# Row maxima of an attention kernel: two neighbouring PSUM banks reduced by one VectorE operation

## The chip, the core and the metric

The kernel runs on one core of a Trainium2 chip. The metric is the device time of one execution in microseconds. Engines in the profile: PE is TensorE (PEld its weight loads), DVE VectorE, ACT ScalarE, POOL GpSimd, SP the engine that issues the DMAs. L607 is line 607 of the kernel.

## What is computed

One transformer layer on 2048 tokens of width 128: a modulated layer norm, causal attention with 16 heads of width 64, rotary positions and a linear position bias, a residual, a second norm and a gated mixture of 8 experts. The change lies in the attention:

```python
q, k, v = jnp.split(jnp.einsum('bsd,dhf->bshf', x, w_qkv) + b_qkv, 3, axis=-1)
q = q * cos + _rotate_half(q) * sin
k = k * cos + _rotate_half(k) * sin
scores = jnp.einsum('bhqd,bhkd->bhqk', q, k) / jnp.sqrt(jnp.float32(f))
scores = jnp.where(causal == 0, -1000000000.0, scores + alibi[None])
weights = jax.nn.softmax(scores, axis=-1)
attn = jnp.einsum('bhqk,bhkd->bhqd', weights, v)
```

## The kernel before

**The attention, head by head.** A head is worked in 18 steps, one for each pair p of score strips (a strip is 128 keys by up to 512 queries). In each step TensorE scores the pair three steps ahead (L1198, L1201, into psA), ScalarE takes the exponential twice, to 16 bits and to 32 bits (L874, L875, both banks of a pair in one operation), GpSimd or VectorE forms the low part of it (`weights_low`, L481), and TensorE weighs the values with both parts (L1228 to L1232). Beside this run the row maxima of the next head (`max_bank` on TensorE, `reduce_bank` on VectorE) and the projection and rope of the head after the next two (L1150 to L1152, L583, L586, GpSimd's sum L1010, ScalarE's high part L862, VectorE's low part L597).

**The row maxima.** Before a head's exponentials the maximum of each query's scores is needed. TensorE computes the scores once more, with queries on the partitions, in 34 banks (`MAXES`, m = 0 to 33), up to 512 keys in each (L1174, and L1179 adds the causal mask). 28 banks hold one block of 128 queries by 512 keys, and 6 hold two smaller pieces. VectorE reduces each piece to one column of `mxp` [128, 16 query tiles, 4 key blocks] (L607). When all are done `maxima` reduces `mxp` to 16 columns (L612), TensorE turns them (L1185), `negate` makes a row of them (L618), a DMA puts it beside the queries, and the scores of that head can begin.

**The ring.** The maximum banks, the turn and the four projected blocks of a head share three banks of psB, bank 1 + k % 3 for the k-th of the 39 entries of `RING`. Two or three entries fall into each step (`RING_AT`): step 7 has banks m = 19 and 20, step 8 has 21 to 23, step 9 24 to 26, step 10 27 and 28, step 11 29 to 31 and the projection of block 0, step 12 32 and 33. Before TensorE writes an entry, `ring_free` waits until the entry three places before it is out of its bank; for a maximum that is the semaphore `s_red`, which `reduce_bank` raises by 1 at the end of each bank. VectorE waits for `s_mm`, which `max_bank` raises at the end of each bank. Each engine works strictly in the order in which its instructions stand.

**The start-up.** Head 0 has no head before it. Its maxima are computed three to a step (`firsts`) beside the projection of the values, in steps 7 to 16, and the last four (m = 30 to 33) in step 17, then those of head 1's first two steps; after that the slots of the 16 heads begin. The last part, from about 780 us on, is the output projection and the experts, with no maxima.

Of the kernel before, what the change touches and what calls it, by code (L numbers as in the profile page):

```python
# [10 lines left out]
ALU = mybir.AluOpType  # L11
# [67 lines left out]
NR = 3  # L79
# [4 lines left out]
for _p in range(NPAIR):  # L84
# [2 lines left out]
    RING_AT.append(list(range(len(RING), len(RING) + len(_new))))  # L87
    RING += _new
assert len(RING) % NR == 0 and NPAIR % NP == 0


def ring_before(k, projecting, projected):
# [44 lines left out]
def firsts(step):  # L137

    n = (step - MAX_FROM) * MAX_PER
    return FIRST[n:n + MAX_PER if step < STEPS - 1 else None] if step >= MAX_FROM else []  # L140
# [95 lines left out]
def wait(engine, semaphore, value):  # L236

    if value > 0:
        engine.wait_ge(semaphore, value)


def build(nc, x, c_col, wmod, cossin, ext, consts, wqk, bqk, wv, bv, wout, bout,
          wg, bg, w1, b1, w2, b2, out):
    ctx = ExitStack()
    with ctx:
# [219 lines left out]
        def index(h):  # L465

            return h.pair * 2 + h.par
# [16 lines left out]
        def ring(k):  # L484
            return psB[:, 1 + (k % NR), :]
# [18 lines left out]
        def _(dve):  # L504
# [92 lines left out]
                dve.tensor_tensor(qk_parts[g.par][:, 1, t], qk[:, t], qk_parts[g.par][:, 0, t],  # L597
                                  ALU.subtract).then_inc(s_lo, 1)

            def reduce_bank(g, k):  # L600
                m = RING[k][1]
                wait(dve, s_mm, g.count(NM, m + 1))
                if m == 0:

                    wait(dve, s_m, g.count(1, 0))
                for qt, k0, w, col, _ in MAXES[m]:
                    red = dve.tensor_reduce(mxp[:, qt, k0 // TB:k0 // TB + 1], ring(k)[:, col:col + w], AX.X, ALU.max)  # L607
                red.then_inc(s_red, 1)

            def maxima(g):  # L610
                wait(dve, s_red, g.count(NM, NM))
# [64 lines left out]
            def slot(h, attend, maximum, placing, projecting):  # L676
                for p in range(NPAIR):
                    if attend:
                        for b in range(NB - 1):
                            if BLOCK_END[b] // 2 + (not PARTED[BLOCK_END[b] // 2]) == p:  # L680
                                normalise(h, b)
                    for k in RING_AT[p] if index(h) or p >= AHEAD else ():
                        kind, n = RING[k]
                        if kind == "max" and maximum:
                            reduce_bank(h.plus(1), k)
                        elif kind == "turn" and maximum:
                            negate(h.plus(1), k)
                        elif kind == "proj" and projecting:
                            rope(h.plus(3), n, ring(k))
                    if maximum and p == MAX_TO - 1:  # L690
                        maxima(h.plus(1))
                    for j in (2 * (p + LOW_LEAD), 2 * (p + LOW_LEAD) + 1):
                        if attend and j < NS and low_by(h, j) == 0:
                            weights_low(dve, h, j)
                        elif maximum and j >= NS and low_by(h.plus(1), j - NS) == 0:
                            weights_low(dve, h.plus(1), j - NS)
                    for g, b in blocks_at(LOW_AT, p, h, projecting, attend and placing):
                        low_block(g, b)
                    if placing and not projecting and p == GATES_AT:
                        gates()  # L700
                    if not maximum and p in OUTPUT_AT:
                        output_weights(OUTPUT_AT.index(p))
                if attend:
                    normalise(h, NB - 1)
# [12 lines left out]
            for step in range(STEPS):  # L717
# [8 lines left out]
                                             ALU.subtract).then_inc(s_vcopy_v, 1)  # L726
                for g, b in at_step(FIRST_ROPE_AT, step):
                    rope(first, b, psB[:, (b + 2) % NB, :])
                for e in firsts(step):
                    reduce_bank(first, e)  # L730
            maxima(first)

            negate(first, RING.index(("turn", 0)))
            for p in range(AHEAD):
                for k in RING_AT[p]:
                    reduce_bank(first.plus(1), k)
            for j in (0, 1):
                if low_by(first, j) == 0:
                    weights_low(dve, first, j)
# [968 lines left out]
```

## Time and profile before

| | |
|---|---|
| median of 3 runs | 1053.55 us (1051.83 to 1054.58) |
| the profiled execution | 1052.14 us, its span 1050.3 us |
| attention with maxima beside it | from about 100 to 780 us |
| dearest group | low parts on GpSimd, L481: 468 operations, 551.7 us |
| reductions of the maximum banks, L607 | 640 operations, 347.8 us of VectorE |
| ScalarE's exponentials, L874 and L875 | 576 operations, 562.6 us |

A time in the profile is counted from the start of the span. Busy time tells how full an engine is, the waits which engine was late for which, and the chain of work which of these waits the end of the kernel depends on. Matmul records overlap one another, since the engine is pipelined, and so do records of VectorE by a little.

### The profile page before, as it was taken

How to read it: one execution, taken by the hardware profiler on the slowest of the kernel's cores; microseconds unless marked ns; L12 is line 12 of the kernel's file. 1: busy time of each engine (PE TensorE's matmuls, PEld its weight loads, DVE VectorE, ACT ScalarE, POOL GpSimd, SP SyncE). 2: the span in 40 equal slices, each digit the busy share in tenths (PEclk: the TensorE clock that was granted, in tenths of full speed). 3: DMA queues.
4: the chain of work that ended last, by engine and by line, in shares of the span. 5: the costliest groups of instructions: out<-in, count | busy, mean ns of one | idle time of the engine just before them, and what ended most of it. 6: DMA issues, size and time to landing. Idle time of an engine off the chain costs nothing.

```text
span 1050.3 us, 26710 instructions
## 1 busy us (share of the span) xinstructions
PE 1001.6 (95%) x10372; PEld 788.4 (75%) x10372; DVE 911.0 (87%) x1544; ACT 790.9 (75%) x992; POOL 744.0 (71%) x623
## 2 busy tenths in 40 slices
PE   4798999999999999999999999999999989999997
PEld 2465787877778877787877778787887857878776
DVE  7795999999999999999999999997857668888887
ACT  4575777877777787877778777877788678878885
POOL 3686898989889898989989899898878680000000
PEclk9996999999999999999999999999999999999999
DMA  8498162634537153453715445272830533134100
GB/s 216 167 278 178 30 151 43 137 85 84 125 59 152 41 129 94 75 129 66 141 48 121 107 62 141 55 137 50 216 124 29 212 90 73 26 66 67 24 11 11
DMA packets 141072, 106.37 MB, mean 101 GB/s; under 512 B 112361, under 2 KB 116978, under 8 KB 140178
## 3 DMA queue, kind: packets, MB, share of 16 engines
q1 hardware_dynamic: 140946, 104.67, 42.8%
q8 instruction: 82, 1.34, 0.5%
q14 instruction: 44, 0.36, 0.1%
HBM read 36.28 MB, written 17.89 MB: 52 GB/s over the span
## 4 chain that ended last, share of the span: by engine, by line
PE 39%; POOL 31%; issue 19%; DVE 7%; ACT 3%; DMA 1%; POOLq 0%; SPq 0%; DVEq 0%; ACTq 0%
POOL prob_lo L481 26%; PE psB L1174 5%; PE psA L1198 4%; PE psA L1201 4%; POOL qk L1010 4%; PE psA L1410 3%; PE psB L1426 3%; PE psB L1428 3%; PE psA L1412 3%; PE psA L1411 3%; PE psB L1427 3%; PE psB L1228 2%; DVE mxp L607 2%; PE psB L1230 2%; PE psB L1232 2%
## 5 line engine op out<-in xcount | busy, mean ns | idle before, releaser
L481 POOL TENSOR_TENSOR prob_lo<-prob,prob_hi 128x512 f16<-128x512 f32 x468 | 551.7, 1202 | 63.7 <-ACT prob L875 59.5
L874 ACT ACTIVATE prob_hi<-psA 128x1024 f16<-128x1024 f32 (+1 forms) x288 | 281.7, 978 | 153.9 <-PE psA L1201 83.8
L607 DVE TENSOR_REDUCE mxp<-psB 128x1 f32<-128x512 f32 (+3 forms) x640 | 347.8, 600 | 23.2 <-PE psB L1179 11.3
L875 ACT ACTIVATE prob<-psA 128x1024 f32<-128x1024 f32 (+1 forms) x288 | 280.9, 975 | 0.0
L1198 PE MATMUL psA<-Qx,Kx 69*128 69x512 f32 (+3 forms) x640 | 240.8, 381 | 2.7 <-ACT prob L875 1.9
L1228 PEld LDWEIGHTS psB<-v,prob_hi 128*128 128x128 f16 x2176 | 200.2, 96 | 57.5 <-issue 27.7
L1228 PE MATMUL psB<-v,prob_hi 128*128 128x65 f16 x2176 | 234.2, 193 | 8.2 <-POOL prob_lo L481 6.5
L1230 PE MATMUL psB<-v,prob_hi 128*128 128x64 f16 x2176 | 233.1, 195 | 0.0
L1232 PE MATMUL psB<-v,prob_lo 128*128 128x65 f16 x2176 | 231.5, 191 | 0.0
L1201 PE MATMUL psA<-Ql,Kl 128*128 128x512 f32 (+3 forms) x640 | 230.0, 369 | 0.0
L1174 PE MATMUL psB<-Kx,Qx 68*128 68x512 f32 (+3 forms) x640 | 207.1, 413 | 2.1 <-DVE mxp L607 0.6
L1232 PEld LDWEIGHTS psB<-v,prob_lo 128*128 128x128 f16 x2176 | 203.0, 99 | 0.0
L1230 PEld LDWEIGHTS psB<-v,prob_hi 128*128 128x128 f16 x2176 | 202.3, 97 | 0.0
L1201 PEld LDWEIGHTS psA<-Ql,Kl 128*128 128x128 f32 x640 | 123.2, 193 | 18.3
L1198 PEld LDWEIGHTS psA<-Qx,Kx 69*128 69x128 f32 x640 | 122.5, 191 | 18.5 <-ACT prob L875 2.3
L1174 PEld LDWEIGHTS psB<-Kx,Qx 68*128 68x128 f32 x640 | 105.3, 193 | 29.0 <-DVE mxp L607 27.2
L481 DVE TENSOR_TENSOR prob_lo<-prob,prob_hi 128x512 f16<-128x512 f32 (+1 forms) x108 | 104.6, 982 | 20.2 <-ACT prob L875 17.8
L967 ACT ACTIVATE qk_parts<-psA,b_sb 128x512 fp32r<-128x512 f32 x128 | 87.9, 689 | 25.5 <-PE psB L1428 25.5
L1010 POOL TENSOR_TENSOR qk<-qk,rope_sin 128x512 f32<-128x512 f32 x56 | 90.7, 1620 | 23.1 <-DVE rope_sin L586 21.5
L794 DVE TENSOR_TENSOR qk_parts<-prob,qk_parts 128x512 fp32r<-128x512 f32 x128 | 86.0, 702 | 12.0 <-ACT qk_parts L967 10.9
L586 DVE SCALAR_TENSOR_TENSOR rope_sin<-psB,bqk_sb,cs 64x512 f32<-64x512 f32 x112 | 84.0, 750 | 3.6
L961 ACT ACTIVATE prob<-psA,b_sb 128x512 f32<-128x512 f32 x96 | 66.2, 689 | 5.4 <-PE psA L1412 5.4
(188 smaller groups left out, 1442.1 us busy)
## 6 DMA issues: line engine op xcount, KB each, us to landing
Kl<-qk_parts SPq DMA_DIRECT2D x128, 128.0 KB, 2.9
Ql<-qk_parts SPq DMA_DIRECT2D x64, 192.0 KB, 3.3
Kx<-qk_parts SPq DMA_DIRECT2D x64, 128.0 KB
v<-v_scratch SPq DMA_DIRECT2D x32, 256.0 KB, 5.7
att_scratch<-att SPq DMA_DIRECT2D x14, 512.0 KB, 4.2
Qx<-qk_parts SPq DMA_DIRECT2D x32, 192.0 KB
v_scratch<-prob_hi SPq DMA_DIRECT2D x16, 256.0 KB, 2.5
v_scratch<-prob_lo SPq DMA_DIRECT2D x16, 256.0 KB, 2.7
```

What stands on the lines that cost most here:

```text
L481: engine.tensor_tensor(strip(prob_lo, h, j), prob[:, j % (2 * NP), c0:c1], strip(prob_hi, h, j), ALU.subtract).then_inc(s_pl[low_by(h, j)], 1)
L607: red = dve.tensor_reduce(mxp[:, qt, k0 // TB:k0 // TB + 1], ring(k)[:, col:col + w], AX.X, ALU.max)
L874: act.activation(prob_hi[:, 2 * n:2 * n + 2, :].rearrange("p a b -> p (a b)")[:, c0:c1], scores, ACT.Exp)
L875: act.activation(prob[:, 2 * (p % NP):2 * (p % NP) + 2, :].rearrange("p a b -> p (a b)")[:, c0:c1], scores, ACT.Exp).then_inc(s_exp, 1)
L967: act.activation(hidden(qk_hi, q), unit_bank(q), ACT.Relu, bias=b1_sb[:, q % NQ:q % NQ + 1]).then_inc(s_hh, 1)
L1010: pool.tensor_tensor(qk[:, t], qk[:, t], rope_sin[:, b % 2, :], ALU.add).then_inc(s_qk, 1)
L1174: mm = pe.matmul(ring(k)[:, col:col + w], Qx[0:KA, g.par, qt * P:(qt + 1) * P], Kx[0:KA, g.par, k0:k0 + w], start=first, stop=True, skip_g ...
L1198: pe.matmul(o, Kx[0:KM, h.par, k], Qx[0:KM, h.par, q0:q0 + w], start=first, stop=False, skip_group_check=True)
L1201: mm = pe.matmul(o, Kl[:, h.par, k], Ql[:, h.par, q0:q0 + w], start=False, stop=True, skip_group_check=True)
L1228: pe.matmul(o, hi, v[:, 0:VW], start=(kt == 0 and t == 0), stop=False, skip_group_check=True)
L1230: pe.matmul(o[:, 0:DH], hi, v[:, VW:VW + DH], start=False, stop=False, skip_group_check=True)
L1232: mm = pe.matmul(o, lo, v[:, 0:VW], start=False, stop=(kt == TPB * b + min(t, 2)), skip_group_check=True)
```

## The change

`reductions()` goes through the 34 banks of a head and pairs bank m with bank m + 1 where both lie side by side in the ring without a wrap, fall into the same step, hold one whole block each, and write neighbouring places of `mxp` (the next key block, or the same key block of the next query tile). `reduce_banks` takes the place of `reduce_bank`: for such a pair it waits until both banks have been written, reduces 128 x 2 x 512 to 128 x 2 by one operation and then raises `s_red` by 2. The pairs are (3,4), (9,10), (16,17), (19,20), (21,22), (24,25), (27,28) and (30,31); all other banks are reduced as before. Within a step the maxima come first and then the turn or the projection, as in the ring's order before. TensorE's code isn't touched.

```diff
--- before.py
+++ after.py
@@ -87,6 +87,24 @@
     RING_AT.append(list(range(len(RING), len(RING) + len(_new))))
     RING += _new
 assert len(RING) % NR == 0 and NPAIR % NP == 0
+
+
+
+
+def reductions():
+    m = 0
+    while m < NM:
+        n, step = 1, 0
+        if m + 1 < NM and (m + 1) % NR and any({m, m + 1} <= set(entries) for entries in RING_AT) and \
+                len(MAXES[m]) == len(MAXES[m + 1]) == 1:
+            (qt, k0, _, _, _), (next_qt, next_k0, _, _, _) = MAXES[m][0], MAXES[m + 1][0]
+            step = (next_qt - qt) * NB + (next_k0 - k0) // TB
+            n = 2 if step in (1, NB) else 1
+        yield m, n, step
+        m += n
+
+
+REDUCTIONS = list(reductions())
 
 
 def ring_before(k, projecting, projected):
@@ -597,15 +615,25 @@
                 dve.tensor_tensor(qk_parts[g.par][:, 1, t], qk[:, t], qk_parts[g.par][:, 0, t],
                                   ALU.subtract).then_inc(s_lo, 1)
 
-            def reduce_bank(g, k):
-                m = RING[k][1]
-                wait(dve, s_mm, g.count(NM, m + 1))
-                if m == 0:
-
-                    wait(dve, s_m, g.count(1, 0))
-                for qt, k0, w, col, _ in MAXES[m]:
-                    red = dve.tensor_reduce(mxp[:, qt, k0 // TB:k0 // TB + 1], ring(k)[:, col:col + w], AX.X, ALU.max)
-                red.then_inc(s_red, 1)
+            def reduce_banks(g, entries):
+
+                at = {RING[k][1]: k for k in entries if RING[k][0] == "max"}
+                for m, n, step in REDUCTIONS:
+                    if m not in at:
+                        continue
+                    bank = 1 + at[m] % NR
+                    wait(dve, s_mm, g.count(NM, m + n))
+                    if m == 0:
+                        wait(dve, s_m, g.count(1, 0))
+                    if n > 1:
+                        qt, k0, _, _, _ = MAXES[m][0]
+                        kb = k0 // TB
+                        to = mxp[:, qt:qt + n, kb] if step == NB else mxp[:, qt, kb:kb + n]
+                        red = dve.tensor_reduce(to, psB[:, bank:bank + n, :], AX.X, ALU.max)
+                    else:
+                        for qt, k0, w, col, _ in MAXES[m]:
+                            red = dve.tensor_reduce(mxp[:, qt, k0 // TB:k0 // TB + 1], psB[:, bank, col:col + w], AX.X, ALU.max)
+                    red.then_inc(s_red, n)
 
             def maxima(g):
                 wait(dve, s_red, g.count(NM, NM))
@@ -679,11 +707,11 @@
                         for b in range(NB - 1):
                             if BLOCK_END[b] // 2 + (not PARTED[BLOCK_END[b] // 2]) == p:
                                 normalise(h, b)
-                    for k in RING_AT[p] if index(h) or p >= AHEAD else ():
+                    if maximum and (index(h) or p >= AHEAD):
+                        reduce_banks(h.plus(1), RING_AT[p])
+                    for k in RING_AT[p]:
                         kind, n = RING[k]
-                        if kind == "max" and maximum:
-                            reduce_bank(h.plus(1), k)
-                        elif kind == "turn" and maximum:
+                        if kind == "turn" and maximum:
                             negate(h.plus(1), k)
                         elif kind == "proj" and projecting:
                             rope(h.plus(3), n, ring(k))
@@ -726,14 +754,12 @@
                                              ALU.subtract).then_inc(s_vcopy_v, 1)
                 for g, b in at_step(FIRST_ROPE_AT, step):
                     rope(first, b, psB[:, (b + 2) % NB, :])
-                for e in firsts(step):
-                    reduce_bank(first, e)
+                reduce_banks(first, firsts(step))
             maxima(first)
 
             negate(first, RING.index(("turn", 0)))
             for p in range(AHEAD):
-                for k in RING_AT[p]:
-                    reduce_bank(first.plus(1), k)
+                reduce_banks(first.plus(1), RING_AT[p])
             for j in (0, 1):
                 if low_by(first, j) == 0:
                     weights_low(dve, first, j)
```

## Rows read from the trace of the kernel before

**Rows 1.** The page's parts 1 and 4: busy time by engine; the chain by engine.

```profile
PE 1001.6 (95%) x10372; PEld 788.4 (75%) x10372; DVE 911.0 (87%) x1544; ACT 790.9 (75%) x992; POOL 744.0 (71%) x623
...
PE 39%; POOL 31%; issue 19%; DVE 7%; ACT 3%; DMA 1%; POOLq 0%; SPq 0%; DVEq 0%; ACTq 0%
```

**Rows 2.** Table by stages, one head: span and busy us of each engine.

```profile
420.00:465.00 45.00, 44.52 (x566) 35.62 (x563) 42.36 (x72) 35.10 (x41) 41.09 (x36) 1.00 0.46 91
```

**Rows 3.** Waits from 100 to 780: engine, for whom: us, times, longest.

```profile
PEld psB L1174 <- DVE mxp L607: 18.4, 69, 0.4
...
DVE qk L583 <- PE psB L1152: 11.4, 26, 0.7
```

**Rows 4.** Chain from 430 to 466: start us, us, what.

```profile
438.06 0.78 PE psB L1174 x3
...
440.54 0.86 PE psB L1174 x3
...
443.35 1.03 POOL prob_lo L481
```

**Rows 5.** Groups of VectorE by shape: count, busy us, mean ns, idle before.

```profile
L607 DVE TENSOR_REDUCE mxp<-psB 128x1 f32<-128x512 f32 x448 | 283.8, 680 | 12.9 <-PE psB L1174 11.1 <-PE psB L1179 1.6
...
L612 DVE TENSOR_REDUCE mx<-mxp 128x16 f32<-128x64 f32 x16 | 3.5, 220 | 0.5
...
L710 DVE TENSOR_REDUCE vscale<-psB 128x1 f32<-128x1024 f32 x1 | 1.2, 1224 | 3.1 <-PE psB L1279 3.1
```

**Rows 6.** Timeline of VectorE, steps 7 to 11: start us, us, operation.

```profile
437.00 1.28 DVE L607 TENSOR_REDUCE mxp<-psB 128x1 f32<-128x512 f32 x2
...
438.96 1.87 DVE L607 TENSOR_REDUCE mxp<-psB 128x1 f32<-128x512 f32 x3
...
442.29 1.87 DVE L607 TENSOR_REDUCE mxp<-psB 128x1 f32<-128x512 f32 x3
...
444.63 3.07 DVE L607 TENSOR_REDUCE mxp<-psB 128x1 f32<-128x512 f32 x5
```

**Rows 7.** Timeline of TensorE's weight loads (and bank 27 and 28's matmuls) there.

```profile
437.88 0.30 PEld L1174 LDWEIGHTS psB<-Kx,Qx 68*128 68x128 f32 x2
438.33 0.19 PEld L1174 LDWEIGHTS psB<-Kx,Qx 68*128 68x128 f32 x1 [0.16 <-DVE mxp L607]
...
440.89 0.19 PEld L1174 LDWEIGHTS psB<-Kx,Qx 68*128 68x128 f32 x1 [0.24 <-DVE mxp L607]
...
443.09 0.19 PEld L1174 LDWEIGHTS psB<-Kx,Qx 68*128 68x128 f32 x1
443.62 0.19 PEld L1174 LDWEIGHTS psB<-Kx,Qx 68*128 68x128 f32 x1 [0.34 <-DVE mxp L607]
...
445.24 0.31 PEld L1174 LDWEIGHTS psB<-Kx,Qx 68*128 68x128 f32 x2
445.96 0.19 PEld L1174 LDWEIGHTS psB<-Kx,Qx 68*128 68x128 f32 x1 [0.41 <-DVE mxp L607]
...
443.12 1.00 PE L1174 MATMUL psB<-Kx,Qx 68*128 68x512 f32 x2
```

**Rows 8.** Chain from 50 to 110, the start-up: start us, us, what.

```profile
82.40 2.50 DVE mxp L607 x4
...
94.24 1.28 ACT L874
```

**Rows 9.** Timeline of TensorE in the start-up, banks 27 to 32.

```profile
81.73 0.63 PE L1174 MATMUL psB<-Kx,Qx 68*128 68x512 f32 x1
...
82.16 0.63 PE L1174 MATMUL psB<-Kx,Qx 68*128 68x512 f32 x1
...
83.15 0.80 PE L1174 MATMUL psB<-Kx,Qx 68*128 68x512 f32 x1
...
84.94 0.80 PE L1174 MATMUL psB<-Kx,Qx 68*128 68x384 f32 x2 [0.27 <-DVE mxp L607]
```

**Rows 10.** Table by stages, start-up; the seventh number is the granted clock.

```profile
81.00:101.40 20.40, 17.07 (x54) 11.53 (x53) 10.43 (x21) 8.44 (x10) 11.44 (x10) 0.50 0.87 177
```

## The prediction, made before the change was run

> **What bounds the kernel now.** I read the page first: TensorE is busy for 95% of the span and VectorE for 87%, but the chain that ended last is TensorE 39%, GpSimd 31% and VectorE only 7% [rows 1]. Then the table by stages: in one head of attention (45 us) TensorE is busy 44.5 us, VectorE 42.4 and GpSimd 41.1 [rows 2]. Three engines are near their limit, so busy time decides nothing, and I went to the waits. In the attention TensorE's weight loads for a maximum bank (L1174) waited for VectorE's reductions 69 times, for 18.4 us in all, never above 0.4 us; and VectorE's rope (L583) waited 26 times for TensorE, 11.4 us [rows 3]. So VectorE is late for TensorE in one part of a head and early in another. The chain over one head shows which of these counts: it runs through the three maximum banks of step 8 (0.78 us) and of step 9 (0.86 us) on TensorE and at 443.35 goes over to GpSimd's low parts; no reduction of VectorE stands on it [rows 4]. The chain over the start-up is another matter: there the reductions themselves are on it (2.50 us for four from 82.40), and from them it leads to the first exponentials at 94.24 [rows 8].
>
> **What the change removes.** Of the 34 maximum banks of a head, eight pairs are merged: (3,4), (9,10), (16,17), (19,20), (21,22), (24,25), (27,28), (30,31). That is 128 operations fewer in 16 heads. A 128x512 reduction takes 0.680 us [rows 5], but the records overlap: two of them take 1.28 us from the first start to the last end, so the second costs 0.60 [rows 6]. The merged form isn't in the trace. The nearest row is the reduction of 1024 columns out of two banks, 1.22 us [rows 5]. That it writes two results instead of one should cost nearly nothing: the reduction of 64 values to 16 results takes 0.220 us [rows 5]. If the engine goes on 0.08 us ahead of the record's end, as it does now (0.68 less 0.60), a pair costs 1.14 instead of 1.20. The saving is 0.05 to 0.06 us by pace and at most 0.14 by durations (2 x 0.68 less 1.22); I take 0.055, since the pace is what the rows of back-to-back reductions show. That is 128 x 0.055 = 7 us of VectorE's work. Should two results break the stream of 1024, the saving is nothing, or a loss of up to some 0.1 a pair.
>
> The Trainium skill gives a larger saving: its page "VectorE: DVE Perf Modes", in the section on the TRN2 errata, puts 120 cycles of fixed cost on an operation that reads PSUM, and "Advanced Engine Details and Errata", section "The Read-Write Bubble", advises larger tiles and one instruction over several PSUM banks. By that estimate a merge saves 0.125 us, 16 us of VectorE's work in all; the rows show less than half of it, because consecutive records overlap.
>
> **What it adds.** Two waits. VectorE doesn't start on the first bank until TensorE has written the second (0.24 us later at full clock), and TensorE gets both banks back only when the long operation has ended: the first one 1.22 instead of 0.68 us after its start, 0.54 us later; the second 0.06 earlier. Behind the waiting reduction on VectorE lie the third bank of the step, the low strips (L481), the low blocks (L597) and the rope; GpSimd and TensorE wait for these. The ring has three banks, and a step takes two or three. The page "PSUM — Partial Sum Buffer" of the Trainium skill, in its summary of rules, says to evacuate PSUM promptly; that is the rule against this change, and which of the two weighs more is what the next two parts work out from rows.
>
> **One head, worked through at 435 to 446 us.** A weight load starts 0.05 us after the reduction that it waits for: the pair (19,20) ends at 438.28 and bank 23 is loaded at 438.33 [rows 6, 7]. After such a load the matmul ends 0.50 later (bank 28: 443.62 to 443.12 + 1.00 [rows 7]), and the next of a group some 0.24 after it (three take 0.78 [rows 4]).
> Step 8: VectorE comes to (19,20) 0.06 early, out of (16,17), at 436.94, and the merged one ends at 438.16. Bank 22 was loaded at 437.98 [rows 7] and now at 438.21; bank 23 follows by pace. The group of step 8 ends 0.10 to 0.11 later than before, on TensorE's part of the chain.
> Step 9: bank 26 waited for the reduction of bank 23 (load at 440.89) [rows 7]. VectorE is now 0.17 early there (three merges), so the load moves to 440.71, and the group ends 0.03 after its old time: 0.11 late, less 0.08 that had been lost there already. This 0.03 goes on into the chain.
> Step 10: the merged (24,25) starts 0.18 early, at 442.11 for 442.29, and ends at 443.33. Bank 27 moves from 443.09 to 443.38, but bank 28, which had waited until 443.62, needs no further wait: the group ends at 444.12 as before [rows 6, 7]. The chain has left TensorE by then in any case.
> Step 11: the merged (27,28) runs from 444.39 to 445.61. Bank 30 moves from 445.36 to 445.66, bank 31 no longer waits until 445.96, and the group ends 0.06 early [rows 6, 7]. VectorE reaches the rope of block 0 some 0.04 early, and what it has gained is gone a step later, where it waits for TensorE's projection anyway [rows 3].
> So most of what VectorE saves pays for the coarser release. Bank waits that stay single (5 for 2) don't change, and the pairs (3,4), (9,10) and (16,17) are asked for late enough. Per head: 0.03 us on the chain. The maxima of 15 heads are taken beside the attention of the head before, and in the last of these VectorE has no rope or low blocks left and lags less, so 14 count: +0.4 us. Bounds: -0.06 a head (all of step 11's gain counts, step 8's loss doesn't) to +0.11 (step 8's loss is never taken back), that is -0.8 to +1.5 us.
>
> **The start-up.** The maxima of head 0 have no attention beside them. Until 81 us the coarser release in groups like 18, (19,20) costs some 0.2 and the shorter work gives most of it back, as in step 8 and 9: +0.06. Then TensorE and VectorE work in lockstep, with TensorE at half its clock (granted 0.50, 1.2 GHz, from 81 to 101.4) [rows 9, 10]. Bank 28 ends at 82.79; the merged (27,28) runs from 82.83 to 84.05 where bank 27 alone was begun at 82.40 [rows 8, 9]. Bank 30 is loaded at 84.10 instead of 83.15 and ends 0.80 later, at 84.90; bank 31 follows by 0.43, at 85.33 (81.73 to 82.16 is that pace) [rows 9]. The merged (30,31) runs 85.37 to 86.59, and bank 32 starts at 86.64 instead of 84.94 [rows 9]. That is 1.7 us, on the chain, with nothing beside it: the row maxima, the turn, the scores and the exponentials all follow [rows 8]. Bounds: the clock. If it comes back at the same moment, the 1.7 us of matmuls pushed behind that run at 0.24 instead of 0.43 us each, which returns 0.75 and leaves 0.95; if its return is put off by more than the delay, each microsecond more costs half of itself, and with 1.7 more than that some 2.6 us. I take 1.7.
>
> **Sum.** +0.4 + 1.7 = +2.1 us. The profiled execution took 1052.14 us, so 1054.2 for it; it lies 1.4 below the median of the runs, 1053.55, and on the median the sum gives 1055.6. The measurement tells about 0.3%, 3.2 us, from no change, so this is no measurable change, on the slow side.
>
> **Rivals.**
> A. VectorE is the real limit of steps 7 to 12, and what it saves comes out of the time. For it: the 69 waits [rows 3] and VectorE's 94% in a head [rows 2]. Against it: the chain has no reduction in it [rows 4]. Six pairs a head lie in that stretch; at 0.055 to 0.14 us each, and 14 heads, it is 4.6 to 11.8 us, say 8, less the start-up's 1.7: 1047. With the 0.125 us of the Trainium skill's "VectorE: DVE Perf Modes" the gain would be 10.5 us before the start-up, an estimate inside the same case.
> B. The ring is too short for pairs (slower). The delays of banks 22 (0.11), 27 (0.29) and 30 (0.18) are not given back, because VectorE isn't early: 0.58 us a head, 14 heads, 8.1 us, and the start-up: 1063.4. It decides from a merged operation of some 1.3 us; at 1.22 step 10 comes out exactly even, and every 0.05 more adds up over four merges to 0.2 a head. For it: the waits are where the pairs are [rows 3, 7]. Against it: the 1.22 us row.
> C. The clock at the start: the longer lockstep keeps TensorE at 1.2 GHz for one more stretch in which the weighting has begun and TensorE is never idle; half of 3 us or so on top of the forecast: 1057 to 1058.
> D. The merge has no effect because it is hardly ever taken: 8 pairs of 34 banks are in the list, so this falls away.
>
> **How the numbers follow.** Forecast 0.66, A 0.11, B 0.13, C 0.10. The forecast lies within 0.3% but for the upper end of its bounds (0.05). A gives faster by over 0.3% in 0.10 and C slower in half of its 0.10. So faster 0.10, same 0.67, slower 0.23. The range of 8 in 10 goes from the mild end of A (1053.55 - 4.6 + 1.7 = 1050.6) to the near part of B: 1050.6 to 1061.
>
> **What would show it.** Merged reductions x128 at 1.22 us, 512 reductions in all on that line. Start-up: bank 32 near 86.6 instead of 84.94, and the first exponentials 1.8 us after 94.24; if not, the lockstep step is wrong. A head, from its bank 0 to the next head's, takes as long as before to 0.1 us; 0.3 less would speak for A, 0.6 more for B. Waits of TensorE for reductions should move from the third bank of a step to the first or second, with about the same sum. The clock's return, now at 101.4, tells C.

## The result and the profile after

The changed kernel took 1058.86 us in the median of 8 runs (1056.57 to 1061.22), the kernel before 1054.68 in 8 runs taken beside it (1051.8 to 1055.91): a ratio of 1.0042, with a 95% interval of 1.0028 to 1.0057. It is slower by 0.4%. That is inside the prediction's range, and a little more than the 0.3% within which it called a result no change; the interval begins just below 0.3%, so the excess over that line isn't clear. The profiled execution took 1057.41 us, its span is 1055.6 against 1050.3.

The page, parts 1 and 4, to be held against [rows 1]:

```profile
PE 997.6 (95%) x10372; PEld 789.7 (75%) x10372; DVE 917.9 (87%) x1416; ACT 791.2 (75%) x992; POOL 739.9 (70%) x623
...
PE 47%; POOL 24%; issue 16%; DVE 8%; ACT 2%; DMA 1%; SPq 1%; POOLq 0%; DVEq 0%; ACTq 0%
```

VectorE has 128 instructions fewer and is busy 7 us longer. A *low block* is the 128x512 operation that makes the low part of a block of queries or keys (L597 before, L615 now), a *low strip* the one that makes the low part of the exponentials (L481, now L499). The groups of VectorE by shape tell where the time went (count, busy us, mean ns, idle before):

```profile
L632 DVE TENSOR_REDUCE mxp<-psB 128x2 f32<-128x1024 f32 x128 | 155.6, 1215 | 5.4 <-PE psB L1200 2.3 <-PE psB L1205 1.8
L635 DVE TENSOR_REDUCE mxp<-psB 128x1 f32<-128x512 f32 x192 | 127.0, 682 | 15.0 <-PE psB L1200 12.3 <-PE psB L1205 1.6
...
L615 DVE TENSOR_TENSOR qk_parts<-qk,qk_parts 128x512 fp32r<-128x512 f32 x56 | 84.0, 1500 | 0.0
```

The merged reduction takes 1.215 us, as the 1.22 us row of [rows 5] had it. The busy time of the reductions of whole banks stays about the same, 282.6 us (155.6 and 127.0) for 283.8, since records that overlap are counted once. The low blocks, which the change doesn't touch, went from 70.0 us in the kernel before (its row: x56, mean 1250 ns) to 84.0. Of these 14 us, 11.1 fall on one block a head, that of step 12, which changes places with an operation of GpSimd (last section) and hardly costs anything, as shown below; 1.7 fall on the blocks of steps 6 and 8, which take up what the reductions ahead of them save; the rest is the start-up's.

The waits between 100 and 780 us, against the 18.4 us in 69 waits of [rows 3]:

```profile
PEld psB L1200 <- DVE mxp L632: 10.6, 41, 0.5
...
PE psB L1200 <- DVE mxp L632: 3.1, 14, 0.4
...
PEld psB L1200 <- DVE mxp L635: 2.5, 15, 0.2
```

TensorE's weight loads wait less, 13.1 us in 56 waits. But weight loads overlap with matmuls in the timelines, and now the matmuls wait too, 3.1 us that weren't in this list before.

Where the 5.3 us of span come from is read from bank 0 of heads 0, 2 and 14 in the timeline of TensorE (start us, us), first in the kernel before, then in the changed one:

```profile
52.43 0.40 PE L1174 MATMUL psB<-Kx,Qx 68*128 68x512 f32 x1
...
143.77 0.47 PE L1174 MATMUL psB<-Kx,Qx 68*128 68x512 f32 x1
...
691.33 0.47 PE L1174 MATMUL psB<-Kx,Qx 68*128 68x512 f32 x1
```

```profile
51.72 0.39 PE L1200 MATMUL psB<-Kx,Qx 68*128 68x512 f32 x1
...
145.20 0.48 PE L1200 MATMUL psB<-Kx,Qx 68*128 68x512 f32 x1
...
696.55 0.48 PE L1200 MATMUL psB<-Kx,Qx 68*128 68x512 f32 x1
```

Up to bank 0 of head 0 it is 0.7 us faster, in a part that the change doesn't touch; there the granted clock was 0.50 from 40.0 to 43.4 us in the kernel before and 1.00 in the changed one. From there to head 2 it takes 93.48 instead of 91.34 us, +2.1: the start-up and one head. The twelve heads from 2 to 14 take 551.35 instead of 547.56, +3.8, or 45.95 instead of 45.63 each. Behind that less than 0.1 us is left. The heads of one kernel lie within 0.07 us of their mean (one head of the changed kernel is 0.15 above it, and e11 below has two kinds), at a granted clock of 1.00, so the mean of twelve in one execution tells 0.05 us a head apart; all experiments below are read by it. The start-up can't be read so finely: from bank 0 of head 0 to that of head 2, the executions whose start-up has no merges took between 90.95 and 92.81 us.

**Where a head loses 0.32 us.** I laid the head that begins at 466.95 over the one of the kernel before that begins at 463.21. Up to bank 21 nothing differs by more than 0.02 us on TensorE, GpSimd and ScalarE. Then the third bank of step 8 comes 0.16 late, that of step 9 0.09, the second of step 10 0.15; VectorE begins the rope of block 0 0.25 late, and at the end of the head all engines are 0.30 late. VectorE's timeline over steps 6 to 9 in the changed kernel:

```profile
485.05 1.39 DVE L615 TENSOR_TENSOR qk_parts<-qk,qk_parts 128x512 fp32r<-128x512 f32 x1
486.36 1.21 DVE L632 TENSOR_REDUCE mxp<-psB 128x2 f32<-128x1024 f32 x1
487.50 0.89 DVE L499 TENSOR_TENSOR prob_lo<-prob,prob_hi 128x512 f16<-128x512 f32 x1
488.31 1.21 DVE L632 TENSOR_REDUCE mxp<-psB 128x2 f32<-128x1024 f32 x1
489.44 0.67 DVE L635 TENSOR_REDUCE mxp<-psB 128x1 f32<-128x512 f32 x1
490.04 1.66 DVE L615 TENSOR_TENSOR qk_parts<-qk,qk_parts 128x512 fp32r<-128x512 f32 x1
491.62 1.21 DVE L632 TENSOR_REDUCE mxp<-psB 128x2 f32<-128x1024 f32 x1
```

and the same steps before:

```profile
481.38 1.32 DVE L597 TENSOR_TENSOR qk_parts<-qk,qk_parts 128x512 fp32r<-128x512 f32 x1
482.63 1.28 DVE L607 TENSOR_REDUCE mxp<-psB 128x1 f32<-128x512 f32 x2
483.83 0.82 DVE L481 TENSOR_TENSOR prob_lo<-prob,prob_hi 128x512 f16<-128x512 f32 x1
484.57 1.87 DVE L607 TENSOR_REDUCE mxp<-psB 128x1 f32<-128x512 f32 x3
486.37 1.61 DVE L597 TENSOR_TENSOR qk_parts<-qk,qk_parts 128x512 fp32r<-128x512 f32 x1
487.90 1.27 DVE L607 TENSOR_REDUCE mxp<-psB 128x1 f32<-128x512 f32 x2
```

Counted from bank 0, the first low block starts at 18.10 instead of 18.17 and ends at 19.49 as before; the low strip starts at 20.55 instead of 20.62 and ends at 21.44 as before; the second low block starts at 23.09 instead of 23.16 and ends at 24.75 instead of 24.77. Each merge's 0.07 us (488.31 to 489.44 is 1.13 for what cost 1.20) is gone at the next of these. GpSimd shows what they wait for; its low part of that moment:

```profile
490.00 1.16 POOL L499 TENSOR_TENSOR prob_lo<-prob,prob_hi 128x512 f16<-128x512 f32 x1
```

It ends at 491.16 and the low block 0.54 later. That distance is 0.54 or 0.55 us in all twelve heads, for the low blocks of steps 6 and 8 and for this low strip, in the kernel before, in the changed one and in e7 below, though they were started at different times. The Trainium skill has the rule, in "SBUF — State Buffer", section "Who interferes with whom": a VectorE instruction with two inputs in SBUF contends with a GpSimd instruction that reads SBUF, and the order of issue decides which one blocks the other. The trace agrees with the 0.55 us above, and `e7_short_18` below tests it. The reductions, which read PSUM, don't take part: one of 512 columns takes 0.67 to 0.69 us whether GpSimd is at work or not.

TensorE's weight loads in steps 10 and 11, to be held against [rows 7]:

```profile
492.89 0.30 PEld L1200 LDWEIGHTS psB<-Kx,Qx 68*128 68x128 f32 x2 [0.32 <-DVE mxp L632]
...
494.75 0.19 PEld L1200 LDWEIGHTS psB<-Kx,Qx 68*128 68x128 f32 x1
495.16 0.30 PEld L1200 LDWEIGHTS psB<-Kx,Qx 68*128 68x128 f32 x2 [0.23 <-DVE mxp L632]
```

In step 10 the two banks now wait for one operation, from 491.62 to 492.83. In the kernel before, [rows 6], VectorE began bank 24 at nearly the same distance from bank 0 (24.73 us; now 24.67) and gave it back after 0.68 us instead of 1.21.

**How the lateness becomes the head's.** At the end of the maxima stands TensorE's turn of them, first before, then in the changed kernel:

```profile
497.38 0.27 PE L1185 MATMUL psB<-eye,mx 128*16 128x128 f32 x1
```

```profile
501.37 0.27 PE L1211 MATMUL psB<-eye,mx 128*16 128x128 f32 x1
```

It comes 34.17 and 34.42 us after bank 0, and the next head begins 11.44 and 11.50 us behind it. This last distance is 11.43 to 11.51 us in every one of the twelve heads of all fourteen kernels here. So a head is as late as its turn, to 0.08 us. It also settles a rival: in ten of the twelve heads of the changed kernel the low block of step 12 takes 1.8 instead of 0.68 us, and `negate` behind it comes 1.1 us later than in the other two. These ten take 11.50 us behind the turn, the other two 11.45; so this costs 0.05 us at the most, and in e4, e5 and e6, where all twelve heads have it, 0.01 to 0.02.

### The profile page after: what moved, and what is told of

The parts are those of the page before. It is cut to its first block, busy times and chain, and to the rows that moved or that the text cites. A ratio compares the mean times of both kernels' runs of the same rounds, so it can differ in the third digit from the quotient of the medians.

```text
span 1055.6 us, 26710 instructions
## 1 busy us (share of the span) xinstructions
PE 997.6 (95%) x10372; PEld 789.7 (75%) x10372; DVE 917.9 (87%) x1416; ACT 791.2 (75%) x992; POOL 739.9 (70%) x623
## 4 chain that ended last, share of the span: by engine, by line
PE 47%; POOL 24%; issue 16%; DVE 8%; ACT 2%; DMA 1%; SPq 1%; POOLq 0%; DVEq 0%; ACTq 0%
POOL prob_lo L499 19%; PE psB L1200 8%; PE psA L1224 5%; PE psA L1227 5%; POOL qk L1036 3%; PE psB L1254 3%; PE psB L1256 3%; PE psA L1436 3%; PE psB L1258 3%; PE psB L1452 3%; PE psA L1437 2%; PE psB L1454 2%; PE psA L1438 2%; PE psB L1453 2%; DVE mxp L632 2%
## 5 line engine op out<-in xcount | busy, mean ns | idle before, releaser
L499 POOL TENSOR_TENSOR prob_lo<-prob,prob_hi 128x512 f16<-128x512 f32 x468 | 552.6, 1205 | 71.2 <-ACT prob L901 67.6
L635 DVE TENSOR_REDUCE mxp<-psB 128x1 f32<-128x512 f32 (+3 forms) x384 | 193.5, 548 | 25.9 <-PE psB L1200 12.3
L1200 PE MATMUL psB<-Kx,Qx 68*128 68x512 f32 (+3 forms) x640 | 201.7, 410 | 7.9 <-DVE mxp L632 7.2
L632 DVE TENSOR_REDUCE mxp<-psB 128x2 f32<-128x1024 f32 x128 | 155.6, 1215 | 5.4 <-PE psB L1200 2.3
L1200 PEld LDWEIGHTS psB<-Kx,Qx 68*128 68x128 f32 x640 | 103.2, 192 | 26.1 <-DVE mxp L632 17.1
L499 DVE TENSOR_TENSOR prob_lo<-prob,prob_hi 128x512 f16<-128x512 f32 (+1 forms) x108 | 103.5, 972 | 19.8 <-ACT prob L901 17.4
L1036 POOL TENSOR_TENSOR qk<-qk,rope_sin 128x512 f32<-128x512 f32 x56 | 85.8, 1531 | 25.0 <-DVE rope_sin L604 24.7
```

What stands on the lines that cost most here:

```text
L499: engine.tensor_tensor(strip(prob_lo, h, j), prob[:, j % (2 * NP), c0:c1], strip(prob_hi, h, j), ALU.subtract).then_inc(s_pl[low_by(h, j)], 1)
L632: red = dve.tensor_reduce(to, psB[:, bank:bank + n, :], AX.X, ALU.max)
L635: red = dve.tensor_reduce(mxp[:, qt, k0 // TB:k0 // TB + 1], psB[:, bank, col:col + w], AX.X, ALU.max)
L1036: pool.tensor_tensor(qk[:, t], qk[:, t], rope_sin[:, b % 2, :], ALU.add).then_inc(s_qk, 1)
L1200: mm = pe.matmul(ring(k)[:, col:col + w], Qx[0:KA, g.par, qt * P:(qt + 1) * P], Kx[0:KA, g.par, k0:k0 + w], start=first, stop=True, skip_g ...
```

## The experiments

Theory T: the coarser release costs where TensorE stands close behind VectorE, which is from bank 19 on; what (19,20) costs is lost again in step 10, so that the head's loss is made by (24,25), (27,28) and (30,31), and the time saved is swallowed on the way. The rivals: each pair costs its share; the merged operation itself is the trouble; it is the wait for the second bank. "A head" is the time from bank 0 of head 2 to bank 0 of head 14, by twelve. Of the experiments e1, e9 and e12 were run 12 times each, the others once, so that only their heads are compared, not their whole time.

| kernel | a head, us | against 45.63 |
|---|---|---|
| before / the change | 45.63 / 45.95 | +0.32 |
| e1, slots only | 45.92 | +0.29 |
| e2, the first five pairs | 45.62 | -0.01 |
| e3, only (24,25) | 45.77 | +0.14 |
| e4, only (27,28) and (30,31) | 45.97 | +0.34 |
| e5, two operations, given back together | 46.09 | +0.46 |
| e6, two operations, the wait alone | 45.81 | +0.18 |
| e7, 0.27 us less ahead of the low block | 45.64 | +0.01 |
| e8, 0.27 us less behind it | 45.37 | -0.26 |
| e9, low blocks earlier | 45.30 | -0.33 |
| e10, e9 with the pairs | 45.40 | -0.23 |
| e11, third low block to step 7 | 47.78 | +2.15 |
| e12, start-up only | 45.63 | 0.00 |

**Start-up or slots.** `e1_slots_only` merges in the slots alone, `e12_start_only` in the start-up alone:

```diff
-            def reduce_banks(g, entries):
+            def reduce_banks(g, entries, pairs=(3, 9, 16, 19, 21, 24, 27, 30)):
...
-                for m, n, step in REDUCTIONS:
+                for m, n, step in (r for m, n, step in REDUCTIONS
+                                   for r in ([(m, n, step)] if n == 1 or m in pairs else [(m, 1, 0), (m + 1, 1, 0)])):
...
-                reduce_banks(first, firsts(step))
+                reduce_banks(first, firsts(step), ())
...
-                reduce_banks(first.plus(1), RING_AT[p])
+                reduce_banks(first.plus(1), RING_AT[p], ())
```

(e12 has the two tuples exchanged.)

> The change with all its pairs, but not in the start-up: the maxima of head 0 and the first six banks of head 1 are reduced one by one. Theory T (the loss has two places: the start-up's lockstep, 1.8 us once, and 0.30 us in every head of the slots): from bank 0 of head 0 to bank 0 of head 1 it takes 35.6 us as before the change, not 36.7; a head in the slots takes 45.94 us as with the change, and the ratio to the kernel before is near 1.003 to 1.004. Rival R1 (the heads' loss is carried over from a late start and not made anew in each): with the start-up as before, a head takes 45.63 and the ratio is 1.000.

> The change in the start-up alone (the maxima of head 0 and the first six banks of head 1); in the slots each bank is reduced by itself as in the kernel before. Theory T (the start-up's lockstep costs 1.2 to 1.8 us once, and a head in the slots is as before): from bank 0 of head 0 to bank 0 of head 1 it takes 36.7 us or so instead of 35.1 to 36.0, a head takes 45.63 us, and the ratio is near 1.0015, which the rounds can hardly tell from 1. Rival R10 (the start-up is hidden behind the placing of operands by DMA): bank 0 of head 1 is late, but bank 0 of head 2 isn't, and the ratio is 1.000.

e1: a ratio of 1.0030 (1.0011 to 1.0049), 45.92 us a head, and 35.05 us from bank 0 of head 0 to that of head 1, where the change has 36.75 (51.72 to 88.47) and the kernel before 35.64. R1 falls: the loss is made anew in each head. e12: 1.0024 (1.0009 to 1.0040), 45.63 us a head, and 37.96 us (52.14 to 90.10), more than expected; bank 0 of head 2 is as late, so nothing hides it, and R10 falls. The two parts add up to the change within their intervals. The lockstep in e12, TensorE's timeline:

```profile
81.79 1.48 PE L1201 MATMUL psB<-Kx,Qx 68*128 68x512 f32 x3
84.23 1.22 PE L1201 MATMUL psB<-Kx,Qx 68*128 68x512 f32 x2 [0.96 <-DVE mxp L633]
86.97 0.80 PE L1201 MATMUL psB<-Kx,Qx 68*128 68x384 f32 x2 [1.38 <-DVE mxp L633]
```

From bank 27 to bank 32 it takes 5.18 us, 81.79 to 86.97, where [rows 9] have 3.21; the forecast was 4.91 (81.73 to 86.64). In the changed kernel's own execution the clock was full until 83.0 us, and it takes 4.61, against 2.98 in e1, where the clock falls at the same point. The clock adds its part. These are the table's stages of half clock in the changed kernel and in e12, against 20.4 us in [rows 10] (the seventh number is the granted clock):

```profile
83.00:103.40 20.40, 15.95 (x76) 11.41 (x75) 8.08 (x15) 8.02 (x10) 10.18 (x10) 0.50 0.81 159
```

```profile
80.40:104.30 23.90, 18.50 (x71) 12.84 (x72) 10.65 (x18) 9.32 (x11) 12.44 (x11) 0.50 0.81 167
```

The stretch ends 2 and 3 us later than in the kernel before, into the weighting of head 0. But its length also differs where the start-up is the kernel's before: 17.1 us in e1, and 23.9 in e2. Counted from bank 0 of head 0, the clock comes back after 51.7 to 52.1 us in all four executions that hold both banks in the start-up or wait for them (the change, e5, e6, e12), and of the ten others after 48.2 to 49.0 in seven and after 51.3 to 51.9 in three. So a later return is likelier with the merges, and not shown to be their doing.

The moment at which the clock falls has to be matched too. In the kernel before, e2, e3 and e12 it falls 28.0 to 28.5 us after bank 0 of head 0, in the change, e1, e4, e5, e6 and e9 to e11 after 30.8 to 31.4. In the first group bank 0 of head 1 comes after 35.64 to 35.96 us, and after 37.96 in e12; in the second after 35.05 to 35.16, and after 36.75 and 36.91 with the change and e5. So the pairs cost the start-up 2.0 to 2.3 us in the one and 1.6 to 1.9 in the other. e6, which waits for both banks but gives each back by itself, takes 35.59, 0.4 to 0.5 more than its group: here too the common release costs most.

**Which pairs.** The same edit with other tuples, none in the start-up: `pairs=(3, 9, 16, 19, 21)` in e2, `(24,)` in e3, `(27, 30)` in e4.

> Only the pairs (3,4), (9,10), (16,17), (19,20) and (21,22), in the slots alone. Theory T (the loss that lasts is made in step 10 and later; what (19,20) costs in step 8, 0.16 us, is lost again in step 10, where TensorE waits for VectorE anyway): a head takes 45.63 us, within 0.03, though the third bank of step 8 is 0.16 late. Rival R2 (each late release adds up): half of the change's loss or more, 45.8 us.

> Only the pair (24,25), in the slots alone. Theory T: bank 27 waits 0.5 us longer, bank 28 ends 0.15 late, and a head takes 45.75 to 45.80 us, since this pair alone makes the 0.14 that TensorE is behind after step 11. Rival R2: an eighth of the loss, 45.67. Rival R3 (the loss comes from the late row maxima alone, and step 10 is made good): 45.63.

> Only the pairs (27,28) and (30,31), in the slots alone. Theory T: VectorE reaches the rope of block 0 some 0.25 us late, the row maxima end 0.25 late, TensorE's turn of them waits for that, and a head takes 45.85 to 45.94 us: nearly the whole loss of the change. Rival R2: a quarter of the loss, 45.71. Rival R3' (only TensorE's delay at bank 30 counts, not VectorE's maxima): 45.63 to 45.8.

The three measured 45.62, 45.77 and 45.97: the first two are inside what theory T gave, the third is 0.03 above it, and R2, R3 and R3' are all missed. That e2 costs nothing, although the third bank of its step 8 is 0.16 late, as with the change, rules out that pairs add up; the lateness is 0.09 in step 9 and gone after bank 28, which waits for VectorE in any case. e3 makes the 0.14, through bank 27's wait; weight loads of step 10 in e3:

```profile
490.11 0.30 PEld L1201 LDWEIGHTS psB<-Kx,Qx 68*128 68x128 f32 x2 [0.39 <-DVE mxp L633]
```

e4 alone costs as much as all eight pairs. The two delays, 0.14 and 0.34, don't add up, and the traces show where the first is lost: bank 30 can't be loaded before (27,28) is done, which is 28.25 us after bank 0 in e4 and 28.16 with the change (in the kernel before it is loaded at 27.77), so that TensorE waits there in any case, and (30,31) has to wait for bank 31.

**Operation, release or wait.**

```diff
-                        red = dve.tensor_reduce(to, psB[:, bank:bank + n, :], AX.X, ALU.max)
+                        for i in range(n):
+                            red = dve.tensor_reduce(to[:, i:i + 1], psB[:, bank + i, :], AX.X, ALU.max)
```

is e5_held; e6_wait_only has

```diff
-                        red = dve.tensor_reduce(to, psB[:, bank:bank + n, :], AX.X, ALU.max)
+                        dve.tensor_reduce(to[:, 0:1], psB[:, bank, :], AX.X, ALU.max).then_inc(s_red, 1)
+                        red = dve.tensor_reduce(to[:, 1:2], psB[:, bank + 1, :], AX.X, ALU.max)
...
-                    red.then_inc(s_red, n)
+                    red.then_inc(s_red, 1)
```

> The change's waits and releases without its merged operation: for each of the eight pairs VectorE waits for both banks, reduces them by two operations of 512, and gives both back after the second. Theory T (the loss is the coarser release; the shorter operation gives back only some 0.06 us at each of the last pairs): a head takes 46.0 to 46.1 us, some 0.1 more than with the change (45.94). Rival R4 (the loss comes from the merged operation itself, such as its reading two banks at once or its two results): back to 45.63.

> As e5_held, but each bank is given back at the end of its own operation: only the wait for the second bank ahead of the first reduction is left of the change. Theory T (the release costs, the wait hardly does, since VectorE lags 0.4 to 1.8 us behind TensorE at all pairs but (30,31)): 45.63 to 45.72 us a head. Rival R5 (the wait for the second bank is what costs): 45.8 to 45.95.

e5: 46.09 us, in the range of T. The merged operation isn't the trouble; it gives back 0.15 us a head of what the handling in pairs costs, 0.46. e6 was a miss: 45.81, where T gave at most 45.72 and R5 at least 45.80. In e6 no bank of TensorE up to 31 is late by more than 0.04. Its loss is one wait, at bank 30. The timeline of VectorE there, and of TensorE:

```profile
495.70 0.68 DVE L636 TENSOR_REDUCE mxp<-psB 128x1 f32<-128x512 f32 x1
496.45 0.69 DVE L632 TENSOR_REDUCE mxp<-psB 128x1 f32<-128x512 f32 x1
497.06 0.68 DVE L633 TENSOR_REDUCE mxp<-psB 128x1 f32<-128x512 f32 x1
```

```profile
495.48 0.86 PE L1201 MATMUL psB<-Kx,Qx 68*128 68x512 f32 x2
496.18 0.23 PE L1206 MATMUL psB<-maskq,eye 128*128 128x128 bf16 x1
```

Bank 29's reduction ends at 496.38, and bank 30's could have followed at 496.30. It waits for bank 31, which is a bank of the diagonal: it is written only when the causal mask has been added, and that matmul's record ends at 496.41. The reduction starts at 496.45, so 0.15 us late: 0.11 of waiting and 0.04 from the release to the start. T had taken this wait for hardly anything. The change has it too: its bank 31, mask included, ends 29.02 us after bank 0, 0.09 later than before, and its merged operation, which could have followed bank 29's at 28.94, starts at 29.13, 0.11 behind that end (495.29 + 0.60 = 495.89 could have been, 496.08 it is).

**What VectorE's time is worth, and where.** The kernel before, with less of the maximum taken at bank 18 (e7) or at bank 24 (e8):

```diff
                 for qt, k0, w, col, _ in MAXES[m]:
+                    if m == 18 and w == 3 * P:
+                        w, col = P, col + 2 * P
```

```diff
                 for qt, k0, w, col, _ in MAXES[m]:
+                    if m == 24:
+                        w = w // 2
```

> The kernel before, with 128 instead of 384 columns reduced in the first piece of bank 18, so 0.27 us less work for VectorE just ahead of its low block in step 6; this leaves 256 keys of 128 queries out of the maximum. Theory T (what VectorE gains is swallowed by the next operation that reads two tensors in SBUF, because that one waits for GpSimd's low part to end): the low block (18.17 to 19.50 us after bank 0) starts 0.27 early and ends at 19.50 as before, and the reduction of bank 19 and the head (45.63) don't move. Rival R6 (the low block takes its time wherever it starts): it ends 0.27 early and bank 19 is reduced 0.27 early.

> The kernel before, with 256 instead of 512 columns reduced of bank 24, so 0.27 us less work for VectorE just behind the low block of step 8 and ahead of banks 27 to 31; this leaves 256 keys of 128 queries out of the maximum. Theory T (VectorE's time is worth something between that low block and the row maxima, and only there): TensorE's waits at banks 28 and 31 shrink and a head gets shorter by 0.15 to 0.27 us, to 45.36 to 45.48. Rival R7 (TensorE or GpSimd sets the head, and VectorE's time is worth nothing anywhere): 45.63.

e7: 45.64. VectorE's timeline, in a head that begins at 462.61:

```profile
480.52 1.60 DVE L597 TENSOR_TENSOR qk_parts<-qk,qk_parts 128x512 fp32r<-128x512 f32 x1
482.04 1.27 DVE L609 TENSOR_REDUCE mxp<-psB 128x1 f32<-128x512 f32 x2
```

The low block starts 17.91 us after bank 0 instead of 18.17 and ends at 19.51 instead of 19.50. The 0.27 us turned into its duration, 1.60 for 1.32. e8: 45.37, the largest gain that T gave. The same 0.27 us, behind the low block, come out of the head's time almost whole, and from bank 29 on everything is 0.25 to 0.27 us earlier. (A shorter reduction of bank 24 also gives back every bank behind it earlier; e8 doesn't part the two.) So VectorE does set the pace, from the low block of step 8 to the row maxima, although no reduction of it stands on the chain of [rows 4].

**A version that beats both.** If that stretch is what counts, the low block of 1.6 us should not lie in it.

```diff
-LOW_AT = [NPAIR + p for p in (5, 6, 8, 12)]
+LOW_AT = [NPAIR + p for p in (3, 5, 6, 12)]
```

is e9; e10 has the eight pairs in the slots besides; e11 has (5, 6, 7, 12).

> The kernel before (no merged operation), with VectorE's first three low blocks taken in steps 3, 5 and 6 instead of 5, 6 and 8, so that none lies behind bank 23; ScalarE's high parts that they need are done by then. Theory T (VectorE's time between bank 24 and the row maxima is worth its full length until TensorE or GpSimd sets the pace, as 0.27 us less there gave 0.26): the low block of 1.6 us leaves that stretch, TensorE's waits at banks 26, 28 and 31 go, and a head takes 45.1 to 45.4 us, a ratio of 0.993 to 0.997. Rival R8 (the same work, moved earlier, makes banks 14 to 18 late and gives it all back): 45.6 us or more.

> As e9_low_early, with the change's eight pairs in the slots alone. Theory T (the coarser release costs where VectorE sets the pace or TensorE stands close behind it): with VectorE early at banks 24 to 31 the merges cost less than the 0.30 us that they cost before, 0.0 to 0.15 us over e9_low_early. Rival R9 (they cost the same 0.30 us wherever the low blocks lie): e9_low_early plus 0.30.

> The kernel before with the third low block alone moved, from step 8 to step 7. Theory T: it now lies ahead of banks 21 to 23, still in the stretch in which VectorE lags, and the sum of its work up to bank 31 is unchanged, so a head takes 45.5 to 45.8 us. Rival R8: later banks 24 and 25 (asked for 0.7 and 0.2 us after their release now) cost more than that, 46.0.

e9: 1049.4 us in the median of 12 runs beside 1053.14 of the kernel before, a ratio of 0.9963 (0.9949 to 0.9977); 45.30 us a head. It is faster than both kernels. VectorE's timeline in a head that begins at 460.11:

```profile
470.72 0.90 DVE L597 TENSOR_TENSOR qk_parts<-qk,qk_parts 128x512 fp32r<-128x512 f32 x1
...
481.47 3.86 DVE L607 TENSOR_REDUCE mxp<-psB 128x1 f32<-128x512 f32 x6
485.80 0.18 DVE L627 RECIPROCAL rden<-psB 128x4 f32<-128x4 f32 x1 [0.47 <-PE psB L1232]
```

The first low block now takes 0.90 in step 3, where VectorE had been idle for 0.57, and steps 8 and 9 are six reductions without a gap; then VectorE waits for TensorE, and of 1.6 us taken out 0.33 are won. TensorE's waits at banks 28 and 31 are gone, that at bank 26 is still 0.18. e10 costs 0.10 more than e9, inside T's 0.15, and by another way: (19,20) makes step 8 late by 0.18, and step 10, which no longer absorbs it, is 0.17 late.

e11 missed by far, 47.78 against 46.0 as the worst that was named. The weight loads of its step 9:

```profile
504.07 0.19 PEld L1174 LDWEIGHTS psB<-Kx,Qx 68*128 68x128 f32 x1 [0.85 <-DVE mxp L607]
504.67 0.19 PEld L1174 LDWEIGHTS psB<-Kx,Qx 68*128 68x128 f32 x1 [0.41 <-DVE mxp L607]
505.27 0.19 PEld L1174 LDWEIGHTS psB<-Kx,Qx 68*128 68x128 f32 x1 [0.41 <-DVE mxp L607]
```

Ahead of banks 21 to 23 the low block delays all three banks of step 9, and TensorE's loads wait 1.7 us in one step. Five of the twelve heads then take 46.9 us and seven 48.4. The table by stages parts them, a head of each kind and a stretch in the longer one (the seventh number is the granted clock):

```profile
480.40:527.20 46.80, 45.22 (x576) 36.08 (x573) 43.10 (x73) 35.15 (x42) 41.69 (x36) 1.00 0.44 96
527.30:575.60 48.30, 46.72 (x577) 37.29 (x574) 43.21 (x73) 35.19 (x42) 41.74 (x36) 0.96 0.44 88
552.90:556.30 3.40, 3.40 (x35) 2.74 (x35) 1.54 (x5) 1.94 (x2) 1.52 (x3) 0.50 0.00 0
```

Up to the three banks of step 9 the two heads differ by no more than 0.05 us; in both TensorE is idle for 0.7 us ahead of bank 24. Behind that step TensorE's granted clock falls to 0.50 (1.2 GHz) for 3.4 us in each of the seven longer heads, and stays at 1.00 in the five others. So the wait itself costs 1.3 us a head, and the half clock 1.5 where it comes, 0.9 in the mean. What decides whether it comes isn't shown.

## Why the prediction came out as it did

The range held the time and the forecast had the sign, but the likeliest case, no measurable change at +2.1 us, was too low by half: the medians taken together differ by 4.2. The chance for slower by over 0.3% had been 0.23. The range held because it reached up into rival B; the sum itself had the start-up right and the heads wrong.

- The merged operation: right. 1.22 us was expected and 1.215 measured, a pace of 1.13 against 1.14. The fixed cost in the Trainium skill's "VectorE: DVE Perf Modes", in the section on the TRN2 errata, gives an estimate of 0.125 us a merge, 16 us in all; the pace measured here saves 0.07 us each, 9 us. Set against e5 the merged operation is worth 0.15 us a head, and the handling in pairs takes 0.46.
- Step 8, right in kind: 0.10 to 0.11 late was forecast, 0.16 came, since the reduction of (19,20) didn't begin early. Step 9: 0.03 forecast, 0.09 measured.
- The step that failed is VectorE's lead in steps 9 and 10: "VectorE is now 0.17 early there (three merges)" and, from it, that the merged (24,25) starts 0.18 early. The last reduction of step 8 was 0.07 early and (24,25) started on time (24.67 us after bank 0 for 24.69), as the low blocks and the low strip ended when GpSimd let them. With that, bank 28 came 0.15 late instead of 0.00. e7 shows the mechanism and e3 its price, 0.14 us a head.
- "The chain has left TensorE by then in any case" failed too. e8 showed VectorE's time worth its full length just there, and e4 that two pairs behind step 9 cost 0.34. The chain gives one sequence of last releases; it ran through GpSimd's low parts. These wait for ScalarE's exponentials and those for TensorE's scores, and TensorE stood waiting for VectorE by 0.2 to 0.4 us in steps 9 to 11.
- Step 11: bank 31 was to end 0.06 early and (30,31) to begin with it. With its mask it ended 0.09 late, and (30,31) began 0.11 behind that; so the rope and the row maxima were 0.25 late instead of 0.04 early. VectorE's lead at (27,28) had been 0.08 instead of 0.24, and e4 shows that (27,28) and (30,31) alone make the head's loss.
- The term for the heads was +0.4 us (bounds -0.8 to +1.5); it measured +3.8 for twelve heads, outside its bounds. Rival B, which had the right mechanism (delays not given back because VectorE isn't early), was priced 0.58 us a head by adding its three delays up; the truth is a half of it, and they don't add up (e3 and e4). The condition that it was tied to, a merged operation of 1.3 us, didn't come: at 1.215 the delays were kept all the same.
- The start-up: 1.7 us forecast (0.95 to 2.6). It measured 2.1 less one head's 0.3, so 1.8, by the change; e12 gave 2.7 from head 0 to head 2 (52.14 to 146.15 is 94.01, against 91.34) with a longer stretch of half clock. With the clock's fall matched it is 1.6 to 2.3 up to head 1. The lockstep term itself held: 5.18 us for 4.91 forecast. The sign that was named for it, the first exponentials 1.8 us later, came as 1.1 (94.64 for 94.24, with bank 0 of head 0 0.7 earlier), in two executions whose clock fell at different points.
- Rival A is half true: VectorE is the limit from step 8 on, but the merges didn't give it time there. Rival C's later return of the clock was seen (2 to 3 us), but also in three executions without merges in the start-up, and its price can't be told from the start-up's.

## What to carry to other kernels

Before a saving on an engine is counted, look for the next operation on it that shares something with another engine: if that one ends when the other engine lets it, what is saved ahead of it is lost, and only what is saved behind it counts (0.27 us less work gave 0.01 us a head ahead of it and 0.26 behind). Two buffers of a three-buffer ring handed over by one operation make the ring shorter, and that has to be priced at each place where the producer stands close behind. An engine off the chain can still set the pace: take a known amount of its work away at two places and see where the time follows. And before two executions are compared stage by stage, the granted clock of each stage has to be the same.

## What the runs showed that was not expected

- One `tensor_tensor` of VectorE, 128x512 out of SBUF, took 0.68 or 1.80 us by what GpSimd was doing: 0.68 for the low block of step 12 in the kernel before, which started 0.08 us ahead of GpSimd's sum, and 1.80 with the change, where it started 0.03 us behind it. A delay of 0.25 us of the one and 0.14 of the other had exchanged the two. Whichever starts first keeps its time, and the other is stretched: GpSimd's sum takes 1.75 us in the first case and 1.28 in the second. First the kernel before, then the changed one:

```profile
497.15 0.68 DVE L597 TENSOR_TENSOR qk_parts<-qk,qk_parts 128x512 fp32r<-128x512 f32 x1
```

```profile
497.23 1.75 POOL L1010 TENSOR_TENSOR qk<-qk,rope_sin 128x512 f32<-128x512 f32 x1
```

```profile
501.14 1.80 DVE L615 TENSOR_TENSOR qk_parts<-qk,qk_parts 128x512 fp32r<-128x512 f32 x1
```

```profile
501.11 1.28 POOL L1036 TENSOR_TENSOR qk<-qk,rope_sin 128x512 f32<-128x512 f32 x1
```

- One wait of VectorE of 0.11 us, for a bank that gets a mask behind its scores, made a head 0.18 us longer (e6), more than half of the change's loss.
- Moving one operation of 1.6 us by one step of a head changed the head by 1.3 us at full clock and by 2.8 where the clock fell (e11), and moving the low blocks by one to two steps changed it by -0.33 (e9).
